# Cross products of the first stage accumulated over both fields in PSUM, and units 0 and 1 placed between them

## The chip, the cores and the metric

One core of a Trainium2 chip runs the whole program. The metric is the device time of one execution in microseconds; the time before is the median of 3 runs, 202.37 us (200.45 to 202.88).

## The reference, cut to what matters

```python
e = jnp.stack([tbl_f[ids[:, f]] for f in range(32)], axis=1)      # 512 x 32 fields x 64
prev_x, cin_outs = e, []
for W, b in ((W0, b0), (W1, b1)):                                  # W0: 128 x 32*32, W1: 128 x 32*128
    x_i = einsum('bmd,bhd->bmhd', e, prev_x).reshape(bsz, m * h, d)
    x_i = einsum('oc,bcd->bod', W, x_i) + b[None, :, None]
    cin_outs.append(x_i.sum(axis=2))
    prev_x = x_i
h = concatenate([concatenate(cin_outs, axis=1), dense_ctx], axis=1)   # 512 x (256 + 16)
h = maximum(h @ W_top1 + b_top1, 0); h = maximum(h @ W_top2 + b_top2, 0)
y = h @ W_top3
```

All data are float32. Only sums over the 64 dimensions of the second layer's result are wanted, so the kernel folds W1 and W0 into coefficients of products of three fields, and contracts these with sums of such products.

## The kernel before, in words

The weights' part comes first. `pair_product` (line 315) multiplies W1 for each of the 32 fields x (128 columns, float32) with the pair weights of W0: 212 columns each, into one of six PSUM banks (`W_BANKS`). ACT and DVE (a third of them) copy the results to `t_sb` as transposed coefficients (`copy_pairs`). `cross_product` (lines 326 and 328) then multiplies the same W1 of each x with cross weights: one matmul of 192 columns, one of 128. ACT copies each result, 320 columns, to the tile `coef` (`copy_cross`). DVE's `fold_near` and `fold_far` (`add_cross`, line 347) add these to the coefficients, each twice, as a product of two fields a and b gets a part from x = a and one from x = b: 70 additions. Then `transpose_coef` (line 400) turns 53 blocks of 128 x 128 in 14 groups over four banks, and `copy_coef` (ACT alone) brings them to `coef`.

The rows' part runs over 16 units of 32 rows. GpSimd gathers 8 x 128 table rows per unit, 128 gathers in all (line 616), into a buffer for four units; a gather of unit u waits for the transposes of unit u - 4. For each half g of a unit PE transposes the gathered rows (`transpose_rows`, line 187), ACT copies them to `xx` and the Gram columns to `prod` (`act_xx` line 268, `act_gram` line 276: in the text "fields in"), and DVE forms the products of fields (`products`, line 285, seven instructions). Then PE forms sums over the 64 dimensions in four groups v per unit (`t_group`): `narrow_group` (line 202) for unit 0, 64 instructions of 77 columns a group, and `wide_group` (line 217) for the rest, 32 instructions of 154 columns. Their results are copied to `t_sb` (`copy_t`): unit 0 by ACT in one instruction a group, unit 1 by ACT and DVE in halves, later units three quarters by ACT. `pack` has four DMAs on SP's queue move a part of `t_sb`. `contract` (line 448) multiplies `t_sb` of a block of two units with the Gram weights and with `coef`, in four parts of 42, 24, 24 and 32 instructions; part 0 of block 0 is the first that needs `coef`, and the last part needs the pack. `sum_z` (line 470) adds up a block, with 32 or 64 columns, and three top layers (lines 506, 517, 535, 552) end each 128 rows.

Each engine works through an order written out by hand. PE before: pair products, with the row transposes of unit 0's first half (0,0) among them; cross products with the transposes of (0,1), (1,0), (1,1) among them; narrow groups of unit 0; coefficient transposes with the transposes of (2,0); wide groups of unit 1 with the transposes of (2,1); then a loop from unit 2 on: contraction part, two groups, transposes of the next unit's half. DVE before: products of unit 0, the fold, products of unit 1, copies of unit 1, products of unit 2. In the loop ACT copies the groups of a half and then brings in the fields of the next unit's half; DVE copies a quarter and forms the next products.

A float32 matmul is two instructions on PE, each with its own weight load (64 loads and 64 matmuls each for the 32 matmuls of lines 326 and 328); a transpose is one.

Of the kernel before, what the change touches and what calls it, by code (L numbers as in the profile page):

```python
# [32 lines left out]
OUTER, INNER, SQUARE, NEXT = 0, 16, 24, 32  # L33
# [6 lines left out]
XS = QUART * WIDE_Z + QUART * HALF  # L40
# [9 lines left out]
NARROW = 1  # L50
# [7 lines left out]
def build(nc, table, ids, base, w1t, w0p, w0x, w0g, cin_b, top1, top1d, top2, top3, b_top, dense, out):  # L58
# [3 lines left out]
    with ExitStack() as ctx:  # L62
# [13 lines left out]
        coef = sb("coef", M * XS)  # L76
# [17 lines left out]
        cross = coef  # L94
# [22 lines left out]
        C_BANKS = (TOP, ACC, TG, TG + 1)  # L117
# [17 lines left out]
        w0_ready = sem("w0_ready")  # L135
        bias_ready = sem("bias_ready")
# [9 lines left out]
        fold_step = sem("fold_step")  # L146
# [10 lines left out]
        CROSS_BY = [0] * M  # L157
        W_BY = PAIR_BY + CROSS_BY
        V_GROUPS = -(-VCOLS // 4)
        COPIER = [0] * V_GROUPS  # L160
        FOLD_NEAR, FOLD_ALL = 10, 12
# [12 lines left out]
        def copier(group, p):  # L174
            return int(p == 1 and (group % 2 == 1 if 8 <= group < 4 * (ALL - 1) else group < 8 or group % 4 > 1))

        def copied(n, groups):
            return sum(copier(i, p) == n if i // 4 >= NARROW else p == n == 0 for i in range(groups) for p in range(2))

# [11 lines left out]
        def narrow_group(pe, u, v):  # L191

            g = v // 2
            p, x0 = prod[2 * (u % 2) + g], g * SUB // 2 * M
            for n in range(GROUP // 2):
                j = GROUP // 2 * (v % 2) + n
                x = x0 + j * M
                for k in range(2):
                    for e in range(2):
                        y = (4 * j + 2 * k + e) * COLS  # L200
                        for r in range(2):
                            last = pe.matmul(bank(TG + 2 * (v % 2) + r, n * COLS, COLS, 32 * (2 * e + k), M),  # L202
                                             xx[u % 2][D * r:D * (r + 1), x:x + M],
                                             p[D * r:D * (r + 1), y:y + COLS], start=True, stop=True)
            return last

        def wide_group(pe, u, v):
# [3 lines left out]
            for n in range(2):  # L211
                for i in range(2):
                    j = 4 * (v % 2) + 2 * i + n
                    x, y = x0 + j * M, 4 * j * COLS
                    for k in range(2):
                        for r in range(2):
                            last = pe.matmul(bank(TG + 2 * (v % 2) + r, 2 * n * COLS, 2 * COLS, 32 * (2 * i + k), M),  # L217
                                             xx[u % 2][D * r:D * (r + 1), x:x + M],
                                             p[D * r:D * (r + 1), y + 2 * k * COLS:y + 2 * (k + 1) * COLS],
                                             start=True, stop=True)  # L220
            return last

        def t_group(pe, u, v):
# [4 lines left out]
            for n in range(2):  # L228
                wait(pe, t_copied[n], copied(n, 4 * u + v - 1))
            last = (narrow_group if u < NARROW else wide_group)(pe, u, v)  # L230
            last.then_inc(t_done, 1)
# [5 lines left out]
        def copy_t(eng, copy, n, u, v):  # L237
# [6 lines left out]
            if u < NARROW:  # L244
                src = at(psum, (TG + 2 * (v % 2)) * BANK, [[1, COLS], [BANK, 2], [COLS, GROUP // 2]])
                dst = at(t_sb, t_at(u) + v * GROUP // 2, [[CHUNK, COLS], [SUB, 2], [1, GROUP // 2]])
                copy(dst, src).then_inc(t_copied[n], 1)
            for p in range(2 if u >= NARROW else 0):
                if copier(4 * u + v, p) != n:
                    continue  # L250
                for e in range(2):
                    src = at(psum, (TG + 2 * (v % 2)) * BANK + e * COLS, [[1, COLS], [BANK, 2], [2 * COLS, 2]], D * p, D)
# [25 lines left out]
        def products(dve, u, g):  # L278
# [13 lines left out]
            pairs(SQUARE, [[COLS, 2 * SUB], [1, QUART]], [[QUART, 2 * SUB], [1, QUART]], 0,  # L292
                  [[QUART, 2 * SUB], [1, QUART]], 0)
            pairs(NEXT, [[COLS, 2 * SUB], [1, 4]], [[QUART, 2 * SUB], [2, 4]], 0, [[QUART, 2 * SUB], [2, 4]], 1)
# [7 lines left out]
        def w_bank_free(pe, n):  # L302

            if n >= len(W_BANKS):
                by = W_BY[n - len(W_BANKS)]
                pe.wait_ge(u_copied[by], W_BY[:n - len(W_BANKS) + 1].count(by))

        def pair_product(pe, x):
# [5 lines left out]
            w_bank_free(pe, x)  # L314
# [4 lines left out]
        def cross_product(pe, x):  # L319

            if x == 0:
                pe.wait_ge(w0_ready, 2)
            w_bank_free(pe, M + x)
            q = x // QUART
            n, w = (M + x) % len(W_BANKS), w1_sb[:, x * O:(x + 1) * O]
# [11 lines left out]
        def copy_cross(eng, copy, x):  # L337
            eng.wait_ge(u_done, M + x + 1)
            copy(cross[:, x * XS:(x + 1) * XS],
                 bank(W_BANKS[(M + x) % len(W_BANKS)], 0, XS)).then_inc(u_copied[CROSS_BY[x]], 1)  # L340

        def add_cross(dve, col, block, field, dims, x, src, src_dims):

            dst = coef_t_at + col * 128 + M * block + field
# [618 lines left out]
```

## Time and profile before

| what | value |
|---|---|
| median of 3 runs | 202.37 us (200.45, 202.37, 202.88) |
| profiled execution | 200.66 us, span 198.5 us |
| granted TensorE clock, mean | 0.991 |
| PE, PE weight loads busy | 182.5 us, 157.5 us |
| DVE, ACT, GpSimd busy | 145.0, 145.6, 124.7 us |

Times in rows are microseconds from the span's start. PE is TensorE's matmul, PEld its weight load, which overlaps; a matmul's shown duration holds its passage through the array, so the pace of a stream is read from the starts. DVE is VectorE, ACT ScalarE, POOL GpSimd, SP the DMA queue's engine. Idle time stands behind a row in brackets, with what ended it.

### The profile page before, as it was taken

How to read it: one execution, taken by the hardware profiler on the slowest of the kernel's cores; microseconds unless marked ns; L12 is line 12 of the kernel's file. 1: busy time of each engine (PE TensorE's matmuls, PEld its weight loads, DVE VectorE, ACT ScalarE, POOL GpSimd, SP SyncE). 2: the span in 40 equal slices, each digit the busy share in tenths (PEclk: the TensorE clock that was granted, in tenths of full speed). 3: DMA queues.
4: the chain of work that ended last, by engine and by line, in shares of the span. 5: the costliest groups of instructions: out<-in, count | busy, mean ns of one | idle time of the engine just before them, and what ended most of it. 6: DMA issues, size and time to landing. Idle time of an engine off the chain costs nothing.

```text
span 198.5 us, 8905 instructions
## 1 busy us (share of the span) xinstructions
PE 182.5 (92%) x3815; PEld 157.5 (79%) x3815; DVE 145.0 (73%) x385; ACT 145.6 (73%) x366; POOL 124.7 (63%) x134
## 2 busy tenths in 40 slices
PE   6999999868679859999999999999999999997985
PEld 6999999757467638867888876788888888896984
DVE  2347969995599999699995779999675797573100
ACT  2588888559729986799778779979677788674433
POOL 3777778877777777777777777777777774000000
PEclk9999999999999996999999999999999999999999
DMA  6981110111142234516211411231141114010100
GB/s 171 341 312 25 26 29 20 33 25 26 30 73 48 73 79 84 126 45 166 48 30 30 79 30 30 45 69 31 30 81 31 30 30 76 0 33 4 28 3 0
DMA packets 16520, 12.26 MB, mean 62 GB/s; under 512 B 12513, under 2 KB 12897, under 8 KB 16482
## 3 DMA queue, kind: packets, MB, share of 16 engines
q1 hardware_dynamic: 12242, 7.44, 14.5%
q0 software_dynamic: 4096, 4.20, 10.1%
q8 instruction: 30, 0.49, 1.0%
q10 hardware_dynamic: 144, 0.07, 0.1%
q14 instruction: 8, 0.07, 0.1%
HBM read 9.59 MB, written 0.00 MB: 48 GB/s over the span
## 4 chain that ended last, share of the span: by engine, by line
PE 67%; ACT 17%; DVE 6%; issue 6%; DMA 2%; SPq 1%; POOL 0%; ACTq 0%; POOLq 0%
PE psum L448 20%; PE psum L217 12%; ACT t_sb L258 9%; PE psum L315 6%; PE psum L326 5%; PE psum L535 4%; PE psum L517 4%; DVE prod L285 4%; PE psum L328 4%; ACT coef L717 3%; PE psum L187 3%; DVE t_sb L254 2%; PE psum L626 2%; PE psum L202 2%; PE psum L506 2%
## 5 line engine op out<-in xcount | busy, mean ns | idle before, releaser
L616 POOL DMA_INDIRECT rows<-table,idx x128 | 124.0, 969 | 40.8 <-issue 38.1
L285 DVE TENSOR_TENSOR prod<-psum,xx 128x512 f32<-128x512 f32 (+2 forms) x224 | 89.7, 474 | 16.4 <-issue 7.8
L258 ACT ACTIVATE t_sb<-psum 64x308 f32<-64x308 f32 (+1 forms) x180 | 76.6, 425 | 21.7 <-PE psum L217 13.8
L448 PE MATMUL psum<-coef,t_sb 128*64 128x128 f32 (+1 forms) x954 | 53.9, 275 | 1.2 <-DMA t_sb<-t_sb 1.2
L448 PEld LDWEIGHTS psum<-coef,t_sb 128*64 128x64 f32 (+1 forms) x954 | 47.4, 131 | 4.9 <-issue 3.4
L217 PE MATMUL psum<-prod,xx 64*32 64x154 f32 x1920 | 42.7, 298 | 6.7 <-ACT coef L717 1.9
L217 PEld LDWEIGHTS psum<-prod,xx 64*32 64x32 f32 x1920 | 30.1, 106 | 14.4 <-issue 9.7
L254 DVE COPY t_sb<-psum 64x308 f32<-64x308 f32 x64 | 30.8, 481 | 7.7 <-PE psum L217 6.3
L717 ACT ACTIVATE coef<-psum 128x320 f32<-128x320 f32 (+2 forms) x46 | 19.9, 488 | 2.5 <-PE psum L328 0.6
L347 DVE TENSOR_TENSOR t_sb<-t_sb,coef 128x64 f32<-128x64 f32 (+6 forms) x70 | 16.3, 305 | 1.6 <-ACT coef L717 1.4
L268 ACT ACTIVATE xx<-psum 128x256 f32<-128x256 f32 x32 | 12.4, 388 | 4.8 <-PE psum L187 4.3
L326 PE MATMUL psum<-t_sb,w_sb 128*128 128x192 f32 x64 | 15.7, 327 | 0.0
L276 ACT ACTIVATE prod<-xx 128x256 f32<-128x256 f32 x32 | 14.0, 438 | 1.0
L717 ACT ACTIVATE t_sb<-psum 128x212 f32<-128x212 f32 x22 | 10.1, 543 | 6.1 <-PE psum L315 6.1
L187 PE MATMUL psum<-ident,rows 128*128 128x128 f32 x64 | 13.9, 300 | 0.0
L328 PE MATMUL psum<-t_sb,w_sb 128*128 128x128 f32 x64 | 12.3, 274 | 0.0
L315 PE MATMUL psum<-t_sb,w_sb 128*128 128x212 f32 x64 | 11.9, 344 | 0.0
L187 PEld LDWEIGHTS psum<-ident,rows 128*128 128x128 f32 x64 | 6.8, 143 | 6.1 <-issue 5.9
L315 PEld LDWEIGHTS psum<-t_sb,w_sb 128*128 128x128 f32 x64 | 11.5, 194 | 0.1
L448 PE MATMUL psum<-w0g_sb,t_sb 128*64 128x128 f32 (+1 forms) x144 | 10.1, 294 | 1.4 <-ACT t_sb L258 1.4
L328 PEld LDWEIGHTS psum<-t_sb,w_sb 128*128 128x128 f32 x64 | 11.3, 190 | 0.0
L448 PEld LDWEIGHTS psum<-w0g_sb,t_sb 128*64 128x64 f32 (+1 forms) x144 | 7.6, 140 | 3.9 <-ACT t_sb L258 2.2
(38 smaller groups left out, 122.8 us busy)
## 6 DMA issues: line engine op xcount, KB each, us to landing
rows<-table,idx POOLq DMA_INDIRECT x128
t_sb<-t_sb SPq DMA_DIRECT2D x28, 64.0 KB
w_sb<-w1t SPq DMA_DIRECT2D x3, 512.0 KB, 6.9
t_sb<-w0x SPq DMA_DIRECT2D x1, 768.0 KB, 9.8
w0g_sb<-w0g SPq DMA_DIRECT2D x1, 512.0 KB, 9.4
w_sb<-top SPq DMA_DIRECT2D x2, 256.0 KB
w_sb<-top SPq DMA_DIRECT2D x1, 512.0 KB
w_sb<-w1t SPq DMA_DIRECT2D x1, 384.0 KB, 4.5
```

What stands on the lines that cost most here:

```text
L187: last = pe.matmul(bank(XT[g], 128 * t, 128), rows[:, c:c + 2 * D], ident[:, :], is_transpose=True, start=True, stop=True)
L217: last = pe.matmul(bank(TG + 2 * (v % 2) + r, 2 * n * COLS, 2 * COLS, 32 * (2 * i + k), M), xx[u % 2][D * r:D * (r + 1), x:x + M], p[D * r ...
L254: last = copy(dst, src)
L258: copy_t(act, lambda o, i: act.activation(o, i, ACT.Copy), 0, u, v)
L285: return dve.tensor_tensor(at(p, col, out), at(psum, XT[g] * BANK + a, first), at(x, x0 + b, second), ALU.mult)
L315: pe.matmul(bank(W_BANKS[x % len(W_BANKS)], 0, 4 * VCOLS), w1_sb[:, x * O:(x + 1) * O], at(t_sb, w0p_at + x // HALF * 4 * VCOLS, [[1, 4 * ...
L326: pe.matmul(bank(W_BANKS[n], 0, QUART * WIDE_Z), w, at(t_sb, w0x_at + q * QUART * WIDE_Z, [[1, QUART * WIDE_Z]]), start=True, stop=True)
L328: pe.matmul(bank(W_BANKS[n], QUART * WIDE_Z, QUART * HALF), w, at(t_sb, w0x_at + (q ^ 1) * QUART * WIDE_Z + Z_HALF[q ^ 1], [[WIDE_Z, QUART ...
L347: return dve.tensor_tensor(at(t_sb, dst, dims), at(t_sb, dst, dims), at(cross, x * XS + src, src_dims), ALU.add)
L448: return pe.matmul(bank(ACC, half * O, O, j, width), t_sb[:, c:c + width], w, start=i < places, stop=i >= n - places, tile_position=(0, j))
L616: pool.indirect_dma_start(rows[:, c:c + D], None, table[:, :], bass.IndirectOffsetOnAxis(ap=idx[:, g:g + 1], axis=0))\
L717: return act.activation(o, i, ACT.Copy)
```

## The change

The cross products of the two fields of a pair are accumulated in PSUM. There are six steps: near steps for the four quarters q of the fields and far steps for the two halves k. A step fills two banks (`CROSS_BANKS`, alternating between two pairs of banks), and DVE adds the banks to the coefficients once, with 2 or 4 instructions; a step waits for the fold of the step two before it. The first two wait until all pair products are copied. The copies of cross products by ACT go, and 70 additions become 20.

The order of the squares and neighbour pairs among the coefficients is changed so that they are three in a row per pair of fields. Unit 0 takes the wide form. The groups and row transposes of units 0 and 1, and those of (2,0), stand between the steps, all their copies on ACT, in two banks. Coefficient transposes use six banks, and DVE copies every second group. Products of (2,0) move ahead of the last fold, and the transposes of (2,1) into the coefficient transposes.

```diff
-        C_BANKS = (TOP, ACC, TG, TG + 1)
+        C_BANKS = (TG + 2, TG + 3, ACC, TOP, TG, TG + 1)
...
-        COPIER = [0] * V_GROUPS
+        COPIER = [(n + 1) % 2 for n in range(V_GROUPS)]
+        NEAR_0, NEAR_1, FAR_0, NEAR_2, NEAR_3, FAR_1 = range(6)
+        CROSS_BANKS = ((TG + 2, TG + 3), (ACC, TOP))
...
-            return int(p == 1 and (group % 2 == 1 if 8 <= group < 4 * (ALL - 1) else group < 8 or group % 4 > 1))
+            return int(p == 1 and group >= 8 and (group % 2 == 1 if group < 4 * (ALL - 1) else group % 4 > 1))
...
+        def cross_bank(pe, step):
+
+            if step < 2:
+                pairs_copied(pe, M)
+            wait(pe, folded, step - 1)
+            return CROSS_BANKS[step % 2]
+
+        def near_product(pe, step, q, h):
+
+            outer, rest = CROSS_BANKS[step % 2]
+            w = w1_sb[:, (q * QUART + h) * O:(q * QUART + h + 1) * O]
+
+            def product(n, col, y, count, stride):
+                return pe.matmul(at(psum, n * BANK + col * WIDE_Z, [[stride * WIDE_Z, count], [1, WIDE_Z]]), w,
+                                 at(t_sb, w0x_at + (q * QUART + y) * WIDE_Z, [[1, count * WIDE_Z]]),
+                                 start=(h == 0 and (n == outer or col == 0)), stop=(h == QUART - 1 and (n == outer or col == NEAR - INNER - 1)))
+
+            i, m = h % 4, h // 4
+            if m == 0:
+                product(outer, 4 * i, 4, 4, 1)
+            else:
+                product(outer, i, 0, 4, 4)
+            if i < 2:
+                product(rest, 4 * m + 2 * i, 4 * m + 2, 2, 1)
+            else:
+                product(rest, 4 * m + i - 2, 4 * m, 2, 2)
+            n = 8 + 3 * (h // 2)
+            if h % 2 == 0:
+                return product(rest, n, h, 2, 1)
+            product(rest, n + 1, h - 1, 1, 1)
+            return product(rest, n + 2, h, 1, 1)
...
-            pe.matmul(bank(W_BANKS[n], 0, QUART * WIDE_Z), w,
-                      at(t_sb, w0x_at + q * QUART * WIDE_Z, [[1, QUART * WIDE_Z]]), start=True, stop=True)
-            pe.matmul(bank(W_BANKS[n], QUART * WIDE_Z, QUART * HALF), w,
-                      at(t_sb, w0x_at + (q ^ 1) * QUART * WIDE_Z + Z_HALF[q ^ 1], [[WIDE_Z, QUART], [1, HALF]]),
-                      start=True, stop=True).then_inc(u_done, 1)
...
+            for h in range(QUART):
+                x = HALF * k + QUART * part + h
+                w = w1_sb[:, x * O:(x + 1) * O]
+                if part == 0:
+                    last = pe.matmul(bank(banks[h // 4], h % 4 * 128, 128), w, at(t_sb, y0, [[WIDE_Z, QUART], [1, HALF]]),
+                                     start=(h % 4 == 0), stop=False)
+                else:
+                    for n in range(2):
+                        last = pe.matmul(at(psum, banks[n] * BANK + h * HALF, [[128, 4], [1, HALF]]), w,
+                                         at(t_sb, y0 + 4 * n * WIDE_Z, [[WIDE_Z, 4], [1, HALF]]),
+                                         start=False, stop=(h == QUART - 1))
...
+        def fold_near(dve, step, q):
+
+            dve.wait_ge(cross_done, step + 1)
...
             for z, f, n in near_parts(q):
...
+                add_cross(dve, OUTER, 16, block, f, outer * BANK + z, WIDE_Z, n)
+                last = add_cross(dve, INNER, NEAR - INNER, block, f, rest * BANK + z, WIDE_Z, n)
+            last.then_inc(folded, 1)
...
+                    last = add_cross(dve, NEAR + 1, FAR, 2 * e + (k ^ half), HALF * (1 - k),
+                                     CROSS_BANKS[step % 2][e] * BANK + half * FAR * HALF, HALF, HALF)
...
             if n == 0:
-                pe.wait_ge(fold_step, FOLD_NEAR)
+                pe.wait_ge(folded, NEAR_3 + 1)
+            if n in (C_BANKS.index(ACC), (NEAR + 1) // 4):
+                pe.wait_ge(folded, FAR_1 + 1)
+            if n == C_BANKS.index(TG):
+                pe.wait_ge(t_copied[0], copied(0, 8))
...
@@ PE
+            near_products(pe, NEAR_0, 0, 0, 2)
+            transpose_rows(pe, 0, 1)
+            near_products(pe, NEAR_0, 0, 2)
             pe.wait_ge(fills_ready, 1)
+            t_group(pe, 0, 0)
+            near_products(pe, NEAR_1, 1, 0, 5)
+            transpose_rows(pe, 1, 0)
+            t_group(pe, 0, 1)
+            near_products(pe, NEAR_1, 1, 5)
+            far_products(pe, FAR_0, 0, 0)
+            t_group(pe, 0, 2)
+            far_products(pe, FAR_0, 0, 1)
+            transpose_rows(pe, 1, 1)
+            t_group(pe, 0, 3)
+            near_products(pe, NEAR_2, 2)
+            t_group(pe, 1, 0)
+            near_products(pe, NEAR_3, 3, 0, 4)
+            t_group(pe, 1, 1)
+            near_products(pe, NEAR_3, 3, 4)
+            transpose_rows(pe, 2, 0)
+            far_products(pe, FAR_1, 1, 0)
+            t_group(pe, 1, 2)
+            far_products(pe, FAR_1, 1, 1)
+            t_group(pe, 1, 3)
             for n in range(V_GROUPS):
                 transpose_coef(pe, n)
+                if n == 8:
+                    transpose_rows(pe, 2, 1)
...
@@ DVE
+            pairs_copied(dve, M)
             products(dve, 0, 0)
+            fold_near(dve, NEAR_0, 0)
             products(dve, 0, 1)
+            fold_near(dve, NEAR_1, 1)
+            products(dve, 1, 0)
+            fold_far(dve, FAR_0, 0)
+            products(dve, 1, 1)
+            fold_near(dve, NEAR_2, 2)
...
+            fold_near(dve, NEAR_3, 3)
             products(dve, 2, 0)
+            fold_far(dve, FAR_1, 1)
+            for n in range(V_GROUPS):
+                if COPIER[n] == 1:
+                    copy_coef(dve, dve.tensor_copy, n)
             products(dve, 2, 1)
```

On SP the wait before the first top weights and the first pack is for the first far step in place of the last cross product.

## Rows read from the trace of the kernel before

**Rows 1.** The page's busy times: us (share of the span) xinstructions.

```profile
PE 182.5 (92%) x3815; PEld 157.5 (79%) x3815; DVE 145.0 (73%) x385; ACT 145.6 (73%) x366; POOL 124.7 (63%) x134
```

**Rows 2.** A window (us, busy by engine, PEclk, DMA); PEclk in 40 slices.

```profile
90.00:120.00 30.00, 29.86 (x708) 25.06 (x704) 24.43 (x59) 23.98 (x65) 22.69 (x25) 1.00 0.29 59
...
PEclk9999999999999996999999999999999999999999
```

**Rows 3.** Timeline of PE, 17 to 61 us: start, us, engine, line, operation.

```profile
17.73 0.49 PE L326 MATMUL psum<-t_sb,w_sb 128*128 128x192 f32 x2
18.05 0.38 PE L328 MATMUL psum<-t_sb,w_sb 128*128 128x128 f32 x2
18.27 0.38 PE L187 MATMUL psum<-ident,rows 128*128 128x128 f32 x2
...
42.30 0.29 PE L202 MATMUL psum<-prod,xx 64*32 64x77 f32 x2 [1.65 <-issue]
42.52 5.02 PE L400 MATMUL psum<-ident,t_sb 128*128 128x128 f32 x44
...
50.62 1.29 PE L217 MATMUL psum<-prod,xx 64*32 64x154 f32 x64 [1.88 <-ACT coef L717]
...
55.79 1.09 PE L448 MATMUL psum<-w0g_sb,t_sb 128*64 128x128 f32 x16 [1.42 <-ACT t_sb L258]
...
58.54 1.38 PE L217 MATMUL psum<-prod,xx 64*32 64x154 f32 x64
59.85 0.44 PE L187 MATMUL psum<-ident,rows 128*128 128x128 f32 x2
60.22 1.53 PE L448 MATMUL psum<-coef,t_sb 128*64 128x128 f32 x24
```

**Rows 4.** Timeline of ACT.

```profile
18.32 0.89 ACT L717 ACTIVATE t_sb<-psum 128x212 f32<-128x212 f32 x2
...
59.50 2.61 ACT L258 ACTIVATE t_sb<-psum 64x308 f32<-64x308 f32 x6 [3.76 <-PE psum L217]
62.13 0.39 ACT L268 ACTIVATE xx<-psum 128x256 f32<-128x256 f32 x1
```

**Rows 5.** Timeline: weight loads and matmuls of 32 and 128 columns.

```profile
187.24 0.52 PEld L470 LDWEIGHTS psum<-stack,acc_sb 128*128 128x128 f32 x4 [0.20 <-issue]
187.24 0.63 PE L470 MATMUL psum<-stack,acc_sb 128*128 128x32 f32 x4
...
101.99 0.53 PEld L517 LDWEIGHTS psum<-w_sb 128*128 128x128 f32 x4
...
102.10 0.61 PE L517 MATMUL psum<-w_sb 128*128 128x128 f32 x4
102.54 0.39 PE L506 MATMUL psum<-w_sb 128*128 128x128 f32 x2
```

**Rows 6.** Groups by line and form, 17 to 57 us: busy us, mean ns.

```profile
L347 DVE TENSOR_TENSOR t_sb<-t_sb,coef 128x256 f32<-128x256 f32 x20 | 7.3, 419 | 1.6 <-ACT coef L717 1.4
...
L285 DVE TENSOR_TENSOR prod<-psum,xx 128x512 f32<-128x512 f32 x13 | 8.4, 683 | 0.9 <-ACT xx L268 0.9
```

**Rows 7.** Timeline of DVE.

```profile
27.82 14.06 DVE L347 TENSOR_TENSOR t_sb<-t_sb,coef 128x256 f32<-128x256 f32 x61 [1.43 <-ACT coef L717]
...
62.60 2.81 DVE L285 TENSOR_TENSOR prod<-psum,xx 128x512 f32<-128x512 f32 x7 [0.44 <-issue]
```

**Rows 8.** Timeline of PE, 73 to 78 us.

```profile
73.22 0.76 PE L217 MATMUL psum<-prod,xx 64*32 64x154 f32 x32 [1.67 <-ACT t_sb L258]
...
76.08 1.91 PE L448 MATMUL psum<-w0g_sb,t_sb 128*64 128x128 f32 x16
```

**Rows 9.** The chain that ended last: start, us, what.

```profile
1.52 4.63 PE psum L626 x20
```

**Rows 10.** Timeline of POOL and of PE, unit 12's gathers and transposes.

```profile
130.41 0.94 POOL L616 DMA_INDIRECT rows<-table,idx  x1 [0.30 <-issue]
...
135.52 0.44 PE L187 MATMUL psum<-ident,rows 128*128 128x128 f32 x2
```

More of the change, by code:

```diff
@@ L174, in copier, with t_bank @@
         def copier(group, p):
-            return int(p == 1 and (group % 2 == 1 if 8 <= group < 4 * (ALL - 1) else group < 8 or group % 4 > 1))
+            return int(p == 1 and group >= 8 and (group % 2 == 1 if group < 4 * (ALL - 1) else group % 4 > 1))
         def copied(n, groups):
-            return sum(copier(i, p) == n if i // 4 >= NARROW else p == n == 0 for i in range(groups) for p in range(2))
+            return sum(copier(i, p) == n for i in range(groups) for p in range(2))
+        def t_bank(u, v):
+            return TG + (2 * (v % 2) if u > 1 else 0)
         def transpose_rows(pe, u, g):
@@ L189, in transpose_rows @@
             last.then_inc(xt_done, 1)
[L191 to L205, printed above, removed]
         def wide_group(pe, u, v):
@@ L228, in t_group @@
             for n in range(2):
[L229 to L231 removed]
+                wait(pe, t_copied[n], copied(n, 4 * u + v - (1 if u > 1 else 0)))
+            wide_group(pe, u, v).then_inc(t_done, 1)
         def t_half(pe, u, g):
@@ L243, in copy_t @@
             eng.wait_ge(t_done, 4 * u + v + 1)
[L244 to L248, printed above, removed]
+            for p in range(2):
                 if copier(4 * u + v, p) != n:
@@ new lines, in near_products, with far_products @@
+        def near_products(pe, step, q, first=0, end=QUART):
+            if first == 0:
+                cross_bank(pe, step)
+            if step == NEAR_0 and first == 0:
+                pe.wait_ge(w0_ready, 2)
+            for h in range(first, end):
+                last = near_product(pe, step, q, h)
+            if end == QUART:
+                last.then_inc(cross_done, 1)
+        def far_products(pe, step, k, part):
+            banks = CROSS_BANKS[step % 2] if part else cross_bank(pe, step)
+            q = 2 * k + 1 - part
+            y0 = w0x_at + q * QUART * WIDE_Z + Z_HALF[q]
+            for h in range(QUART):
[5 more added lines that the diff above has]
+                else:
+                    for n in range(2):
+                        last = pe.matmul(at(psum, banks[n] * BANK + h * HALF, [[128, 4], [1, HALF]]), w,
+                                         at(t_sb, y0 + 4 * n * WIDE_Z, [[WIDE_Z, 4], [1, HALF]]),
+                                         start=False, stop=(h == QUART - 1))
+            if part == 1:
+                last.then_inc(cross_done, 1)
@@ L335, in copy_pairs, with add_cross @@
             copy(at(t_sb, coef_t_at + x, [[M, 4], [128, VCOLS]]), src).then_inc(u_copied[PAIR_BY[x]], 1)
[L337 to L346, printed above, removed]
-            return dve.tensor_tensor(at(t_sb, dst, dims), at(t_sb, dst, dims),
-                                     at(cross, x * XS + src, src_dims), ALU.add)
+        def add_cross(dve, col, count, block, field, src, step, n):
+            dims = [[128, count], [1, n]]
+            out = at(t_sb, coef_t_at + col * 128 + M * block + field, dims)
+            return dve.tensor_tensor(out, out, at(psum, src, [[step, count], [1, n]]), ALU.add)
         def near_parts(q):
@@ L355, in near_parts @@
             return [(Z_HALF[q], HALF * (1 - k), HALF), (Z_QUART[q], HALF * k + QUART * (1 - e), QUART)]
[L357 to L359 removed]
+        def fold_near(dve, step, q):
+            dve.wait_ge(cross_done, step + 1)
+            outer, rest = CROSS_BANKS[step % 2]
+            block = 2 * (q % 2) + q // 2
             for z, f, n in near_parts(q):
[L361 to L371 removed]
```

163 lines of the change are left out of this document (40 added, 123 removed).

## The prediction

> **What bounds the kernel now.** I read the page's busy shares first. PE is busy 92% of the span, more than any other engine [rows 1], so the question is which stretch it waits in and which it fills. The windows answer the second half: from 90 to 120 us it is busy 29.86 of 30 us [rows 2], and later windows look alike. What is late when unit 2 begins is therefore late at the end, unless units 2 to 5 give it back. The change lies wholly before that point, so I take the start of the first contraction, at 55.79 us [rows 3], as the mark and work out where it will be.
>
> The PE timeline up to the mark shows the old order: cross products from 17.73 us, one x each 0.55 us (0.32 for 192 columns and 0.22 for 128, two instructions each), with row transposes between, until 36 us; narrow groups of unit 0; a wait of 1.65 us; 53 coefficient transposes from 42.52 us, 44 of them at 0.1105 us; unit 1; contraction at 55.79 us [rows 3]. The cross stage is bound by PE: it issues without a gap, while DVE's fold runs behind it and is done at 41.88 us [rows 7].
>
> **The change part by part.** *Cross products.* Per x there were two matmuls, four instructions: 128 instructions in all, 32 x 0.55 = 17.6 us. Afterwards a near step has, for each of 8 h, one product of 96 columns, one of 48, and for even h one more of 48, for odd h two of 24. That is 4 x 3 + 4 x 4 = 28 matmuls, 56 instructions. A far step has 8 matmuls of 128 columns and 16 of 64: 48 instructions. Four near and two far steps make 4 x 56 + 2 x 48 = 320 instructions. The columns do not change (before 32 x 320 = 10,240; after 4 x 8 x 192 + 2 x (8 x 128 + 16 x 64) = 10,240), but the number of weight loads goes from 128 to 320, each of 128 columns of float32.
>
> So the sum hangs on what an instruction with a full weight load and few columns costs. The trace has four such in a row in sum_z, with 32 columns: their loads last 0.52 us together. Four loads of the first top layer, with 128 columns, last 0.53 us [rows 5]. A quarter of the columns, the same time: the load sets the pace, not the columns. Four in 0.44 us (102.10 to 102.54) is 0.11 us, and I take 0.112 us each. Loads are not left out where two matmuls share weights: the two products of one x share theirs today, and each of their four instructions has its own load in the counts. The bounds: below, columns alone, from 192 columns in 0.165 us, which is 0.86 ns a column: a near step 16 x 0.083 + 24 x 0.041 + 16 x 0.021 = 2.65 us, a far step 16 x 0.112 + 32 x 0.055 = 3.55 us, together 17.7 us. Above, every instruction at the low clock, as the 20 of the warm-up in 4.63 us [rows 9], 0.23 us each: 73.6 us. I take 320 x 0.112 = 35.8 us, because the rows with 32 columns are the nearest; the ends are kept for the range.
>
> Two rules of the Trainium skill's page "TensorE: Matmul & The Clock Gate" disagree here. Its table in "Back-to-back issue gap" gives a matmul of 1 to 64 columns about 60 cycles, 25 ns; by that and its formula for more columns the 320 would be near 10.3 us, an estimate. Its section "LDWEIGHTS (loading the stationary operand)" gives a load of P columns P/1.2 ns, 107 ns for 128, which speaks against cutting matmuls up; that sum would be 34 us. The trace sides with the second: 0.11 us at 32 columns as at 128.
>
> *Start.* The first near step waits for all pair copies, because its banks are those of the pairs. ACT ends the last at 18.32 + 0.89 = 19.21 us [rows 4]; before, x = 0 began at 17.73. PE stands for 1.5 us, with everything of it queued behind. So 19.2.
>
> *Groups of units 0 and 1.* Eight wide groups. Two take 59.85 - 58.54 = 1.31 us, 0.66 each; alone between 128-wide matmuls each also pays changes of tile shape: a pair of transposes between such changes takes 0.37 us instead of 0.22 [rows 3]. I take 0.8 each, 6.4 us. The narrow form of unit 0 goes with the old order.
>
> *Transposes.* Five pairs of row transposes, 5 x 0.22 = 1.1. The coefficient transposes stay 53 x 0.1105 = 5.9 us; with six banks and two copying engines they run at PE's pace, where ACT alone stretched the stage to 50.62 us, 8.1 after its start [rows 3]. The copy of 512 columns on DVE is not shown; its ends are the DVE rows of 256 and of 512, 0.42 and 0.68 us [rows 6]. I take 0.68, the one that reads PSUM: seven make 4.8 us, under PE's 5.9. At 0.42 nothing changes either, as PE sets the pace.
>
> *Waits added on PE.* Each step waits for the fold two before it, and everything on PE queues behind it. The fold reads PSUM: 384 and 480 elements for a near step, 4 x 256 for a far one. The price of such an addition from PSUM is not shown: 256 elements took 0.42 us from SBUF, and the products read 512 from PSUM in 0.68, which is less for each. I take the dearer, so 864/256 x 0.42 = 1.4 us and 1.7 us, with products of 2.8 us between, the cheaper a sixth less [rows 6, 7]. A step lasts 5.4 to 6.3 us on PE and the fold has one whole step in which to finish: hidden, 4 x 1.4 + 2 x 1.7 = 9 us. Without that cover each would cost its 1.4 to 1.7. Groups wait for ACT's copies of the group before, 4 x 0.43 = 1.7 us [rows 4], against 3 us or more of matmuls between groups: hidden. The fifth coefficient group waits for the copies of the last group of unit 1, 1.85 us after it, where PE arrives after 1.77: 0.1. The last coefficient copy before the contraction: 0.35.
>
> *Sum.* 19.2 + 35.8 + 6.4 + 1.1 + 5.9 + 0.1 + 0.35 = 68.9 us for the mark, 13.1 us behind 55.79.
>
> *What follows the mark.* DVE now has products (2,0) behind it, which before ran during the first contraction. That is worth nothing: the next products, of (3,0), started at 62.60, when ACT's xx of 62.13 was there, which stood behind ACT's six copies from 59.50, which stood behind group (2,0) on PE at 58.54, 2.75 us behind the mark [rows 3, 4, 7]. The chain is counted from the mark and moves with it. From there DVE runs without a gap until PE becomes the bound. SP's first pack moves to the copies of unit 1, ahead of the mark, and its users stand 12 us behind it. POOL waits for the transposes of four units before; the tightest, of (3,0), come near 73 us (59.85 + 13.1), and the 57th gather, which needs them, stands at 130.41 - 43 x 1.25 (0.94 and 0.30 idle) = 76.7 [rows 10]. So 13.1 us reach the end: 200.66 (the profiled execution; span 198.5 and 2.2 around it) + 13.1 = 213.8. The median of the runs is 1.7 above the profiled one; I add half of that, as I don't know whether it stays: **214.5 us**.
>
> **Rivals.** *Columns set the pace (the other side).* If consecutive products with the same weights hid their loads, the cross stage would take 17.7 us, the mark would come at 50.7, 5.1 early, and the time would be 196.4. It decides from 0.071 us a mean instruction ((35.8 - 13.1)/320): under that the kernel gains. For it: the columns are the same and PE waits less. Against: rows 5. Nor could it gain much more: gather 100, the last that the transposes of (12,0) need, ends at 131.35 and they stand at 135.52 [rows 10], 4.2 us less the landing; so 196 to 199. Chance 0.08. (The table in the Trainium skill's page "TensorE: Matmul & The Clock Gate", section "Back-to-back issue gap", is a rule of this kind.)
> *In between.* Loads partly hidden, some 0.085 us a mean instruction: mark 4.5 late, 206. Chance 0.08.
> *The clock.* Small products use the array for less than half the time (24 columns are 0.02 of 0.112 us). The granted clock is at 9 tenths or more in all of the forty slices but one, 74.4 to 79.4 us, where it is 6, so most of that slice passed at the lower level, 1.2 GHz: PE had stood idle for 1.67 us, and 16 instructions of a contraction soon after show 1.91 us where the first 16 show 1.09 [rows 2, 3, 8]. If half of the 320 ran at the lower level, at 0.23 as in rows 9, 160 x 0.118 = 19 us more: 233. Against: after the idle 1.65 us ahead of 42.30 and 1.88 ahead of 50.62 the slices show no fall, and the new stage has instructions without a gap. Chance 0.10.
> *The forecast*, with waits of 2 us that I missed, or the clock's dip near 76 us gone (0.8 us on those 16 instructions, perhaps as much again beside them): 0.74, own range 211 to 219.
>
> **How the numbers follow.** Two per cent of 202.37, 198.3 to 206.4, is about what a measurement tells from no change. Faster: 0.05 of the first rival. Within: the rest of it and most of the second, 0.08. Slower: 0.87. The range, 207 to 222, holds the forecast, a part of the second rival and a clock lost for a short while.
>
> **What would show it.** Right: 320 cross instructions at 0.112 us from about 19.2 us on; the first contraction near 69; DVE and ACT idle over half of 20 to 60 us; from there the old intervals, 13 us later. Wrong: near-step instructions at 0.05 us or a mark before 60 (columns); clock windows under 1.00 between 20 and 60 (clock); PE idle ahead of a near or far step (the folds); intervals between later contractions shorter than before (given back).

## The result, and the profile after

The changed kernel is slower: 213.31 us, the median of 10 runs (211.56 to 228.16), against 201.3 of the kernel before in 10 runs beside it. The ratio is 1.060, 95% interval 1.055 to 1.065. Three of the ten runs took 226 to 228 us at a mean granted clock of 0.92 to 0.93; the ratio leaves them out, and no trace shows where in the kernel they lost the clock. The profiled execution took 213.35 us, span 211.5, which is 12.7 and 13.0 more than the one of before.

The timeline of PE in the changed kernel, from the first near step to the first contraction:

```profile
19.70 1.74 PE L309 MATMUL psum<-t_sb,w_sb 128*128 128x96 f32 x14 [1.34 <-ACT t_sb L733]
21.29 0.42 PE L186 MATMUL psum<-ident,rows 128*128 128x128 f32 x2
21.54 4.77 PE L309 MATMUL psum<-t_sb,w_sb 128*128 128x96 f32 x42
26.24 0.75 PE L200 MATMUL psum<-prod,xx 64*32 64x154 f32 x32
26.92 4.00 PE L309 MATMUL psum<-t_sb,w_sb 128*128 128x96 f32 x34
...
34.24 2.03 PE L348 MATMUL psum<-t_sb,w_sb 128*128 128x128 f32 x16
36.21 0.76 PE L200 MATMUL psum<-prod,xx 64*32 64x154 f32 x32
36.89 3.79 PE L352 MATMUL psum<-t_sb,w_sb 128*128 128x64 f32 x32
...
41.52 6.43 PE L309 MATMUL psum<-t_sb,w_sb 128*128 128x96 f32 x56
47.88 0.76 PE L200 MATMUL psum<-prod,xx 64*32 64x154 f32 x32
...
62.16 0.75 PE L200 MATMUL psum<-prod,xx 64*32 64x154 f32 x32
62.85 4.47 PE L407 MATMUL psum<-ident,t_sb 128*128 128x128 f32 x36
...
67.37 2.02 PE L407 MATMUL psum<-ident,t_sb 128*128 128x128 f32 x17
70.11 1.09 PE L455 MATMUL psum<-w0g_sb,t_sb 128*64 128x128 f32 x16 [0.72 <-ACT coef L733]
71.01 1.69 PE L455 MATMUL psum<-coef,t_sb 128*64 128x128 f32 x26
72.63 1.29 PE L200 MATMUL psum<-prod,xx 64*32 64x154 f32 x64
```

L309 is a near step's product, L348 and L352 are the two parts of a far step, L200 a group, L186 row transposes, L407 coefficient transposes, L455 the contraction. A row that merges several forms names the first. Read it by starts: a near step that nothing interrupts runs from 41.52 to 47.88, 56 instructions in 6.36 us. PE waits once, 1.34 us ahead of 19.70, and then not again until the copies of the last coefficients. Between these two points the answer to [rows 3] is a stream of loads. The groups by form give the counts (count, busy us, mean ns; a mean holds the passage through the array and is no pace):

```profile
L309 PE MATMUL psum<-t_sb,w_sb 128*128 128x48 f32 x96 | 14.7, 262 | 0.0
L309 PE MATMUL psum<-t_sb,w_sb 128*128 128x96 f32 x64 | 13.9, 299 | 1.3 <-ACT t_sb L733 1.3
...
L309 PE MATMUL psum<-t_sb,w_sb 128*128 128x24 f32 x64 | 9.4, 266 | 0.0
L352 PE MATMUL psum<-t_sb,w_sb 128*128 128x64 f32 x64 | 7.6, 276 | 0.0
...
L348 PE MATMUL psum<-t_sb,w_sb 128*128 128x128 f32 x32 | 4.0, 278 | 0.0
```

96 + 64 + 64 products in L309, 64 in L352 and 32 in L348 are the 320 that were counted. At 0.11 us each, the products of 24, 48 and 96 columns of a near step run at the pace that [rows 5] showed for 32 and for 128. DVE and ACT stand idle beside them: in the next rows of DVE each fold waits for PE (the answer to [rows 7], where the fold had 61 instructions without a gap), and ACT waits the same way for groups.

```profile
26.34 1.12 DVE L367 TENSOR_TENSOR t_sb<-t_sb,psum 128x384 f32<-128x384 f32 x2 [3.85 <-PE psum L309]
...
34.44 1.25 DVE L367 TENSOR_TENSOR t_sb<-t_sb,psum 128x256 f32<-128x256 f32 x4 [4.26 <-PE psum L309]
...
40.71 1.42 DVE L367 TENSOR_TENSOR t_sb<-t_sb,psum 128x256 f32<-128x256 f32 x4 [2.30 <-PE psum L352]
...
62.27 1.42 DVE L367 TENSOR_TENSOR t_sb<-t_sb,psum 128x256 f32<-128x256 f32 x4 [2.60 <-PE psum L352]
```

The windows of the stretch (us, busy of PE, PEld, DVE, ACT and POOL, PEclk, DMA) have PE at 10.00 of 10, DVE at 3.8 to 5.8 and ACT at 3.6 to 4.3:

```profile
30.00:40.00 10.00, 10.00 (x141) 9.23 (x140) 4.16 (x12) 4.09 (x10) 7.56 (x9) 1.00 0.13 29
40.00:50.00 10.00, 10.00 (x142) 9.32 (x140) 5.79 (x18) 3.61 (x9) 7.56 (x9) 1.00 0.14 29
50.00:60.00 10.00, 10.00 (x141) 9.36 (x140) 3.84 (x9) 4.26 (x11) 7.56 (x9) 1.00 0.13 29
```

The page's clock in 40 slices is the answer to [rows 2]. No slice of the new stretch lost the clock; it drops, for a part of two slices (84.6 to 95.2 us), only after the contraction has begun, as before:

```profile
PEclk9999999999999999889999999999999999999999
```

After the mark the chain that was counted from it is there again, where [rows 4, 7] had 59.50, 62.13 and 62.60. On ACT the six copies and the xx behind them:

```profile
73.55 2.61 ACT L236 ACTIVATE t_sb<-psum 64x308 f32<-64x308 f32 x6 [3.85 <-PE psum L200]
76.18 0.38 ACT L246 ACTIVATE xx<-psum 128x256 f32<-128x256 f32 x1
```

and on DVE the products of (3,0), 0.47 us behind that xx as before:

```profile
76.65 2.81 DVE L263 TENSOR_TENSOR prod<-psum,xx 128x512 f32<-128x512 f32 x7 [1.67 <-issue]
```

### The profile page after: what moved, and what is told of

It is laid out like the page before. It is cut to its first block, busy times and chain, and to the rows that moved or that the text cites. A ratio compares the mean times of both kernels' runs of the same rounds, so it can differ in the third digit from the quotient of the medians.

```text
span 211.5 us, 8976 instructions
## 1 busy us (share of the span) xinstructions
PE 199.7 (94%) x3879; PEld 173.9 (82%) x3879; DVE 137.2 (65%) x334; ACT 137.9 (65%) x347; POOL 121.6 (57%) x134
## 4 chain that ended last, share of the span: by engine, by line
PE 70%; ACT 13%; DVE 6%; issue 4%; DMA 4%; SPq 1%; ACTq 0%
PE psum L455 18%; PE psum L200 13%; PE psum L309 12%; ACT t_sb L236 8%; PE psum L287 5%; PE psum L542 4%; PE psum L352 4%; PE psum L524 3%; PE psum L186 3%; DVE prod L263 3%; DMA w_sb<-w1t 2%; DVE t_sb L232 2%; PE psum L513 2%; PE psum L477 2%; PE psum L348 2%
## 5 line engine op out<-in xcount | busy, mean ns | idle before, releaser
L623 POOL DMA_INDIRECT rows<-table,idx x128 | 120.9, 945 | 41.7 <-issue 38.1
L236 ACT ACTIVATE t_sb<-psum 64x308 f32<-64x308 f32 x200 | 84.0, 420 | 35.9 <-PE psum L200 32.9
L455 PE MATMUL psum<-coef,t_sb 128*64 128x128 f32 (+1 forms) x954 | 53.7, 275 | 0.8 <-DMA t_sb<-t_sb 0.8
L455 PEld LDWEIGHTS psum<-coef,t_sb 128*64 128x64 f32 (+1 forms) x954 | 47.0, 131 | 4.6 <-issue 3.4
L200 PE MATMUL psum<-prod,xx 64*32 64x154 f32 x2048 | 45.4, 298 | 4.2 <-DVE prod L263 1.7
L200 PEld LDWEIGHTS psum<-prod,xx 64*32 64x32 f32 x2048 | 31.5, 106 | 11.9 <-issue 9.9
L232 DVE COPY t_sb<-psum 64x308 f32<-64x308 f32 x56 | 26.9, 481 | 4.4 <-PE psum L200 3.4
L309 PEld LDWEIGHTS psum<-t_sb,w_sb 128*128 128x128 f32 x224 | 25.5, 192 | 2.9 <-ACT t_sb L733 1.7
L309 PE MATMUL psum<-t_sb,w_sb 128*128 128x48 f32 (+2 forms) x224 | 26.2, 274 | 1.3 <-ACT t_sb L733 1.3
L367 DVE TENSOR_TENSOR t_sb<-t_sb,psum 128x256 f32<-128x256 f32 (+5 forms) x20 | 7.6, 436 | 22.3 <-PE psum L309 17.4
L246 ACT ACTIVATE xx<-psum 128x256 f32<-128x256 f32 x32 | 12.3, 384 | 12.7 <-PE psum L186 12.1
L186 PE MATMUL psum<-ident,rows 128*128 128x128 f32 x64 | 14.0, 301 | 0.0
L287 PE MATMUL psum<-t_sb,w_sb 128*128 128x212 f32 x64 | 12.3, 348 | 0.1
L287 PEld LDWEIGHTS psum<-t_sb,w_sb 128*128 128x128 f32 x64 | 11.6, 195 | 0.4 <-DMA w_sb<-w1t 0.4
L186 PEld LDWEIGHTS psum<-ident,rows 128*128 128x128 f32 x64 | 7.0, 147 | 5.9 <-issue 5.7
L455 PE MATMUL psum<-w0g_sb,t_sb 128*64 128x128 f32 (+1 forms) x144 | 9.7, 292 | 0.7 <-ACT coef L733 0.7
L455 PEld LDWEIGHTS psum<-w0g_sb,t_sb 128*64 128x64 f32 (+1 forms) x144 | 7.5, 140 | 2.6 <-ACT coef L733 0.9
L361 DVE COPY t_sb<-psum 128x212 f32<-128x212 f32 x10 | 5.2, 524 | 6.7 <-PE psum L287 6.7
L524 PE MATMUL psum<-w_sb 128*128 128x128 f32 x64 | 9.3, 275 | 0.0
```

What stands on the lines that cost most here:

```text
L186: last = pe.matmul(bank(XT[g], 128 * t, 128), rows[:, c:c + 2 * D], ident[:, :], is_transpose=True, start=True, stop=True)
L200: last = pe.matmul(bank(t_bank(u, v) + r, 2 * n * COLS, 2 * COLS, 32 * (2 * i + k), M), xx[u % 2][D * r:D * (r + 1), x:x + M], p[D * r:D * ...
L232: last = copy(dst, src)
L236: copy_t(act, lambda o, i: act.activation(o, i, ACT.Copy), 0, u, v)
L246: act.activation(xx[u % 2][:, x0:x0 + SUB // 2 * M], bank(XT[g], 0, SUB // 2 * M), ACT.Copy).then_inc(xx_ready, 1)
L287: pe.matmul(bank(W_BANKS[x % len(W_BANKS)], 0, 4 * VCOLS), w1_sb[:, x * O:(x + 1) * O], at(t_sb, w0p_at + x // HALF * 4 * VCOLS, [[1, 4 * ...
```

## The experiments

Each was measured beside runs of the kernel before on its chip; ratios are to that kernel, in brackets the 95% interval. The theory is that the stretch before the first contraction is bound by PE, and PE by the number of its weight loads. The rivals: columns set the pace, or the folds and waits of the new order do. A third one is tested by no run: every product has one load, so a fixed price of an instruction and the price of its load change together in all of them. Against it stand rows of the same trace: 16 instructions of the contraction, with 128 moving columns and 64 stationary ones, go from 70.11 to 71.01, 0.056 us each. They use another tile shape, so this is an argument and no test; "loads" below means instructions, each with its load of 128 columns.

**More columns at the same number of loads.** The near products into the second bank all become 96 columns wide.

```diff
             def product(n, col, y, count, stride):
+                begin, end = h == 0, h == QUART - 1
+                if n == rest:
+                    t = turn[0]
+                    turn[0] += 1
+                    col, y, count, stride = 4 * (t % 5), 0, 4, 1
+                    begin, end = t == 0, t == 19
...
-                                 start=(h == 0 and (n == outer or col == 0)), stop=(h == QUART - 1 and (n == outer or col == NEAR - INNER - 1)))
+                                 start=begin, stop=end)
```

> The changed kernel with the same 56 instructions in a near step, but the products of 24 and 48 columns made 96 wide; the second bank then holds other sums, so the near coefficients beyond the outer 16 are not the reference's. Columns of a near step 2688 instead of 1536. Theory (weight loads set the pace): nothing, first contraction at 70.1 within 0.4, 213.3. Rival (columns set the pace, 0.86 ns each and instruction): 4 x 1152 x 2 x 0.86 ns = 7.9 us more, 221.

Measured: 213.32 us, ratio 1.064 (1.058 to 1.070). From the timeline of PE in this kernel:

```profile
41.78 6.49 PE L316 MATMUL psum<-t_sb,w_sb 128*128 128x96 f32 x56
48.20 0.75 PE L200 MATMUL psum<-prod,xx 64*32 64x154 f32 x32
...
70.41 1.09 PE L462 MATMUL psum<-w0g_sb,t_sb 128*64 128x128 f32 x16 [0.72 <-ACT coef L740]
```

The undisturbed near step lasts from 41.78 to 48.20, 6.42 us instead of 6.36, with 1152 columns more in its 28 products, and the contraction begins at 70.41. That columns set the pace, up to 96, is out.

**The same columns in fewer loads.**

```diff
-            i, m = h % 4, h // 4
...
-            product(rest, n + 1, h - 1, 1, 1)
-            return product(rest, n + 2, h, 1, 1)
+            b = outer if h < 4 else rest
+            return pe.matmul(bank(b, h % 2 * QUART * WIDE_Z, QUART * WIDE_Z), w,
+                             at(t_sb, w0x_at + q * QUART * WIDE_Z, [[1, QUART * WIDE_Z]]),
+                             start=(h % 4 == 0), stop=(h % 4 == 3))
...
-                last = add_cross(dve, INNER, NEAR - INNER, block, f, rest * BANK + z, WIDE_Z, n)
+                last = add_cross(dve, INNER, 16, block, f, rest * BANK + z, WIDE_Z, n)
```

> The changed kernel with one product of 192 columns per h in place of three or four with the same 192 columns together; the fold reads 16 in place of 20 columns of the second bank. The near coefficients are not the reference's. Theory (weight loads): a near step 16 x 0.165 = 2.6 us instead of 56 x 0.112 = 6.3, four steps 14.5 us less, first contraction near 56, 199 to 200.5. Rival (columns): the columns are the same, no change, 213.3. Rival (folds and the waits of the new order): the steps shrink, but waits for the folds appear on PE and less than half of the 14.5 us is won, over 206.

Measured: 200.43 us, ratio 1.000 (0.996 to 1.004).

```profile
34.55 2.87 PE L314 MATMUL psum<-t_sb,w_sb 128*128 128x192 f32 x16
37.35 0.75 PE L200 MATMUL psum<-prod,xx 64*32 64x154 f32 x32
...
40.00 0.76 PE L200 MATMUL psum<-prod,xx 64*32 64x154 f32 x32 [0.39 <-ACT t_sb L236]
...
56.43 1.09 PE L445 MATMUL psum<-w0g_sb,t_sb 128*64 128x128 f32 x16 [0.72 <-ACT coef L723]
```

A near step takes 34.55 to 37.35, 2.80 us. Everything else of the new order is still there, its folds and waits too (a fold reads 16 instead of 20 columns of the second bank), and the loss is gone: 0.060 of the ratio is 12 us, of the 14.5 that the loads were counted at. The one wait that is new on PE in the stretch is 0.39 us, for ACT's copies, none for a fold.

**Loads alone, in the old order.** The kernel before, each cross product cut into halves.

```diff
+            for i in range(2):
+                pe.matmul(bank(W_BANKS[n], 4 * i * WIDE_Z, 4 * WIDE_Z), w,
+                          at(t_sb, w0x_at + (q * QUART + 4 * i) * WIDE_Z, [[1, 4 * WIDE_Z]]), start=True, stop=True)
...
+            last.then_inc(u_done, 1)
```

> The kernel before, with its order and its fold, but each cross product cut in two halves (96 and 96, 64 and 64 columns): 256 weight loads instead of 128, the same columns and results. Theory (weight loads): 256 x 0.112 = 28.7 us instead of 17.6, 11.1 more, all of it at the end: 212 against 201 of the kernel before, ratio 1.055. Rival (columns, or the new order and its waits): no change, ratio 1.00.

Measured: ratio 1.046 (1.040 to 1.052), 9.2 us on 200, where 1.055 was expected. The cross products of its timeline:

```profile
20.78 0.64 PE L327 MATMUL psum<-t_sb,w_sb 128*128 128x96 f32 x4
21.25 0.58 PE L330 MATMUL psum<-t_sb,w_sb 128*128 128x64 f32 x4
21.67 0.64 PE L327 MATMUL psum<-t_sb,w_sb 128*128 128x96 f32 x4
```

One x from 20.78 to 21.67, 0.89 us instead of 0.55: eight loads of 0.111. The granted clock of this execution was 1.00 here, and fell only behind the cross products (0.83 from 50 to 60 us, 0.976 over the span). The cross products, with the three pairs of transposes among them, take 29.2 us (18.88 to 48.08) instead of 18.4 (17.73 to 36.09), so 10.8 of the 11.1 us arrive there. The direction and most of the size are there without any part of the change; where 1.6 of them are won back before the end is open.

**The fold twice.** Twenty more additions on DVE, into a part of `coef` that is not in use yet.

```diff
+            dve.tensor_tensor(at(coef, twice[0], [[1, count * n]]), out, at(psum, src, [[step, count], [1, n]]), ALU.add)
+            twice[0] += count * n
             return dve.tensor_tensor(out, out, at(psum, src, [[step, count], [1, n]]), ALU.add)
```

> The changed kernel with every addition of the fold issued twice (the first time into a part of coef that is not in use yet): DVE has 20 additions more, some 7.6 us, all ahead of the first contraction. Theory (the folds lie beside PE's stream): only the last fold shows, as PE stands right behind it: 0 to 1.5 us more, 213.3 to 215. Rival (the folds that PE waits for set the pace): most of the 7.6 us, 219 or more.

Measured: 214.99 us, ratio 1.066 (1.056 to 1.075), against 1.060: of 7.6 us about a sixth (0.006 x 200 = 1.2), with intervals that overlap. The timeline shows where it sits:

```profile
63.28 1.09 PE L411 MATMUL psum<-ident,t_sb 128*128 128x128 f32 x8
65.49 3.28 PE L411 MATMUL psum<-ident,t_sb 128*128 128x128 f32 x28 [1.12 <-DVE t_sb L371]
...
71.57 1.09 PE L459 MATMUL psum<-w0g_sb,t_sb 128*64 128x128 f32 x16 [0.72 <-ACT coef L737]
```

Groups 0 and 1 of the coefficients, then PE waits 1.12 us for the last fold; ahead of the near and far steps there is no wait for a fold. (Of the 1.46 us by which this contraction is later than 70.11, 0.43 are a later start of the first step.) The folds of the change were hidden.

**The start.** The first near step waits only for the pairs in its banks.

```diff
-                pairs_copied(pe, M)
+                pairs_copied(pe, M if step else 28)
...
+            pairs_copied(pe, M)
             pe.wait_ge(fills_ready, 1)
             t_group(pe, 0, 0)
```

> The changed kernel, but the first near step waits only for the pair copies up to x = 27, the last that lie in its two banks; the first group waits for all. Theory (the stretch is bound by PE's stream of 320 weight loads): the step begins near 18.5 us instead of 19.70, the first contraction near 68.9 instead of 70.11, the time 1.2 us under the changed kernel's, some 212. Rival (folds or copies set the pace of the stretch): the start moves and the contraction does not, 213.3.

Measured: 211.17 us, ratio 1.052 (1.046 to 1.058), 1.5 us less by the ratios.

```profile
18.39 1.64 PE L309 MATMUL psum<-t_sb,w_sb 128*128 128x96 f32 x14
...
68.59 1.09 PE L455 MATMUL psum<-w0g_sb,t_sb 128*64 128x128 f32 x16 [0.72 <-ACT coef L734]
```

1.31 us earlier at the start and 1.52 at the contraction (70.11 before): nothing between holds it back.

**Fewer loads with the reference's results.** In a group of four fields the ten sums are laid out in the bank so that each h reaches its four by one access pattern of two strides; a bf16 matmul with zeros opens the bank, and the fold takes the sums apart. The early start is in it.

```diff
-            if i < 2:
-                product(rest, 4 * m + 2 * i, 4 * m + 2, 2, 1)
...
+            first, step1, step0 = ((0, 4, 1), (1, 6, 1), (4, -1, 3), (5, 1, 3))[i]
+            return pe.matmul(at(psum, rest * BANK + (10 * m + first) * WIDE_Z,
+                                [[step1 * WIDE_Z, 2], [step0 * WIDE_Z, 2], [1, WIDE_Z]]), w,
+                             at(t_sb, w0x_at + (q * QUART + 4 * m) * WIDE_Z, [[1, 4 * WIDE_Z]]),
+                             start=False, stop=(h == QUART - 1))
...
+            if first == 0:
+                pe.matmul(bank(CROSS_BANKS[step % 2][1], 0, (NEAR - INNER) * WIDE_Z), zeros[:, 0:128], zeros[:, 0:(NEAR - INNER) * WIDE_Z],
+                          start=True, stop=False)
...
+                for m in range(2):
+                    add(INNER + 4 * m, [(2, 2), (1, 2)], 10 * m + 4, (3, 1))
+                for n1 in range(2):
+                    last = add(SQUARE + 3 * n1, [(6, 2), (1, 3)], 3 * n1, (10, 1 + 2 * n1))
```

> The reference's results with fewer loads: in a near step the products into the second bank become one of 96 columns for each h (the sums in another order in the bank, which is first filled with zeros by one bf16 matmul; the fold of a part takes 5 additions instead of 2), 32 loads and 0.25 us instead of 56 loads; and the early start. Theory (weight loads): 4 x (6.3 - 3.85) = 9.8 us and the start's 1.3 less than the changed kernel, first contraction near 59, ratio to the kernel before 1.060 - 0.055 = 1.005. Rival (folds and waits of the new order): DVE has 18 additions more and PE waits for them, ratio over 1.02.

Measured: 201.31 us, ratio 1.008 (1.003 to 1.013), 1.005 expected; the first contraction begins at 58.90. With all its sums in PSUM the kernel is thus no faster than the one before.

```profile
58.90 1.09 PE L464 MATMUL psum<-w0g_sb,t_sb 128*64 128x128 f32 x16 [0.72 <-ACT coef L744]
```

**Far steps without sums in PSUM.** Besides, each half of a far step goes to banks of its own as eight products of 128 columns; DVE adds them, the second half in eight pieces. Groups (1,2) and (1,3), the transposes and the products of (2,0), the banks of the coefficient transposes and the split of their copies were moved as well, so that the step from the kernel above is not the loads' alone.

```diff
+                last = pe.matmul(bank(banks[h // 4], h % 4 * 128, 128), w1_sb[:, x * O:(x + 1) * O],
+                                 at(t_sb, y0, [[WIDE_Z, QUART], [1, HALF]]), start=(h % 4 == 0), stop=(h % 4 == 3))
...
+                    for n in range(2):
+                        out = at(t_sb, coef_t_at + (NEAR + 1 + 4 * n) * 128 + M * block + HALF * (1 - k),
+                                 [[QUART * 128, 2], [128, 4], [1, HALF]])
+                        src = at(psum, banks[n] * BANK + (4 * e + 2 * half) * HALF, [[HALF, 2], [128, 4], [1, HALF]])
```

> As the kernel with merged near products and early start, and each far step as two steps without sums in PSUM: 16 products of 128 columns a field half instead of 8 of 128 and 16 of 64, 32 loads instead of 48, added to the coefficients by 12 additions instead of 4; ACT copies nine of fourteen coefficient groups. 192 loads in all. Theory: 2 x 16 x 0.112 = 3.6 us less than that kernel where the folds stay hidden, ratio to before 0.987; up to 1.5 us of it lost where a far step (1.8 us) is shorter than its fold (2.3), 0.995. Rival (DVE is the bound by now): no gain over the kernel with merged near products.

Measured: 198.32 us, ratio 0.986 (0.981 to 0.992): faster than both kernels, 1.4% less than the one before. From its page, the clock:

```profile
PEclk9999999999999999999999999999999999999999
```

and from its timeline of PE, the first contractions of blocks 0 and 2:

```profile
55.58 1.09 PE L467 MATMUL psum<-w0g_sb,t_sb 128*64 128x128 f32 x16 [0.58 <-ACT coef L747]
...
90.70 1.09 PE L467 MATMUL psum<-w0g_sb,t_sb 128*64 128x128 f32 x16
```

and from the kernel before, the first contraction of block 2:

```profile
92.42 1.09 PE L448 MATMUL psum<-w0g_sb,t_sb 128*64 128x128 f32 x16
```

It has 192 loads (and four of bf16 zeros); the contraction begins at 55.58, 3.3 us ahead of the kernel above and about as early as in the kernel before (55.79), and its span is 196.3 us. So of 2.2 us of span 2.0 are won behind the mark: in this profile no slice of the clock falls, and the first two blocks take 35.1 us (55.58 to 90.70) instead of 36.6 (55.79 to 92.42). That accounts for 1.5; the rest is open. Not all of this is the new order's, as some executions of the kernel before keep the clock too. At a granted clock of 1.00 three runs of this kernel took 197.4 to 198.2 us and four of the kernel before 198.0 to 199.4; at 0.991 it was 198.5 to 198.7 against 200.1 and more. At an equal clock the gain is thus some 1 to 2 us.

**One part of the change alone.** The kernel before, two of its last four coefficient groups copied by DVE.

```diff
-        COPIER = [0] * V_GROUPS
+        COPIER = [int(n > 9 and n % 2 == 0) for n in range(V_GROUPS)]
```

> The kernel before with one part of the change alone: two of the last four coefficient groups are copied by DVE instead of ACT. Theory: ACT's copies end the coefficient stage there at 50.6 us, DVE is busy with products of unit 1 until 47.3; two copies of 0.5 us fewer, so 0.5 to 1.0 us less, ratio 0.995 to 0.998. Rival (the stage is PE's or the fold's): no change.

Measured: 199.83 us, ratio 0.994 (0.990 to 0.998), about as expected. The second copier is at most a small gain in the old order; it is other parts of the change that cost.

The kernels side by side:

| kernel | order | weight loads of the cross products | ratio |
|---|---|---|---|
| before | old | 128 | 1 |
| before, halves | old | 256 | 1.046 |
| changed, 192 columns an h (other sums) | new | 160 | 1.000 |
| merged near products, far steps apart, early start | new | 192 | 0.986 |
| merged near products, early start | new | 224 | 1.008 |
| changed, early start | new | 320 | 1.052 |
| changed | new | 320 | 1.060 |
| changed, more columns (other sums) | new | 320 | 1.064 |

Within the new order the ratio follows the loads, not the columns; the 160 of the third line lie above the 192 of the fourth, as 64 of them have 192 columns (0.165 us in place of 0.112), they lack the early start, and the fourth's order differs in more than its loads.

## Why the prediction was right, point by point

The time came out 1.2 us under the forecast, and the mark 1.2 us over it, by terms that went both ways. The price of a load and the path were right. That 13.0 us of span stand beside the forecast 13.1 is in part luck: the mark was 1.2 us too late, and 1.3 us came back behind it.

*Start*, 19.2: 19.70. ACT's copies ended 0.45 us later in this execution; its page shows pair products (L287) waiting 0.4 us for the transfer of W1. The early-start run shows that this term is paid in full.

*Cross products and groups*, 35.8 + 6.4 = 42.2: from 19.70 to 62.85 are 43.15 us; less four pairs of row transposes (1.15) leaves 42.0. From start to start a group takes 0.68, 5.4 in all, and the products 36.6, or 0.114 an instruction; but a part of this belongs to the groups. The last product ahead of a group takes 0.20 us to the group's start (47.68 to 47.88) and the first behind it 0.19 to the next (48.56 to 48.75), instead of 0.11:

```profile
47.68 0.27 PE L309 MATMUL psum<-t_sb,w_sb 128*128 128x24 f32 x1
...
48.75 0.35 PE L309 MATMUL psum<-t_sb,w_sb 128*128 128x96 f32 x2
```

With these two changes of shape a group costs 0.85, near the 0.8 of the estimate, and a product 0.11. The choice of 0.112 from the rows of 32 columns, against 0.055 by columns, was the step that decided the sign, and the runs with more columns and with fewer loads show it. Of the Trainium skill's page "TensorE: Matmul & The Clock Gate", the section "LDWEIGHTS (loading the stationary operand)", 107 ns for 128 columns, agrees with this. The prediction set the table in its section "Back-to-back issue gap" against it, 25 ns for up to 64 columns; by that section's own words the table's gaps leave the weight load out, so the two do not disagree, and a sum by the table alone was no forecast for products that each have a load.

*Coefficient stage with its waits*, 5.9 + 0.2 for the last pair of rows + 0.1 + 0.35: 62.85 to 70.11, 7.3 us. The first 36 transposes ran at 0.119, and the wait for the last copies was 0.72 instead of 0.35.

*Folds hidden*: shown by the run with the doubled fold. A near fold cost 1.1 to 1.3 us, a far one 1.4.

*What follows the mark*: the chain through ACT stood again between group and products. That products (2,0) lie ahead of the mark was argued to be worth nothing; group (2,0) began 2.52 us behind the mark (70.11 to 72.63) instead of 2.75, so some 0.2 us may be theirs. Of the mark's 14.3 us only 13.0 reached the end. 0.5 came back in the first two blocks, to the first contraction of block 2:

```profile
106.27 1.09 PE L455 MATMUL psum<-w0g_sb,t_sb 128*64 128x128 f32 x16
```

These are 36.2 us (70.11 to 106.27) against 36.6, at a granted clock of 0.95 in both, so it is not the clock. 0.3 were lost again in the next blocks, and 1.2 came back from the contraction at 161.81 on (147.65 before), where PE's wait for the last pack's DMA, for one, was 0.76 instead of 1.20 us. The chain was taken to move with its mark to the last; it does within a tenth. What shortened the last blocks was not tested. POOL, which the prediction saw at the 57th gather at 76.7, came to it at 73.3 and waited 1.23 us for the transposes of (3,0):

```profile
74.56 0.94 POOL L623 DMA_INDIRECT rows<-table,idx  x1 [1.23 <-PE psum L186]
```

Its last gather starts at 163.2 all the same, ahead of the 165.4 of before.

*The median*: 0.85 us were added because the three runs shown lay above the profiled execution. In ten runs the median of before was 201.3, 0.6 over its profile, and that of the changed kernel, 213.31, lay on its profile's 213.35, so the addition was not needed.

*Rivals*: columns are excluded, and a fold as the bound too. The clock held through the stretch in the one execution that was profiled; more is not shown. The clock rival's 0.23 us came from the warm-up of [rows 9], in which no row shows a lowered clock; where the fall is on record, 16 instructions of a contraction took 1.65 us (90.16 to 91.81) instead of 0.90, so a factor near two is borne out.

## What to carry to other kernels

Count weight loads before columns: a float32 matmul with 128 stationary columns cost 0.11 us for each of its two instructions whether it moved 24 columns or 128, so splitting products to let PSUM do the sums gave 12 us away, although the columns were the same and DVE and ACT had less to do. Laying the near sums out so that one product covers them took most of the loss back, with the early start (1.008); a gain (0.986) came only when the far sums were left to DVE, which stood idle, as well. And a profile shows the price in advance, if one looks for the instruction with the fewest columns under a full load.

## What was not expected of the hardware

GpSimd's gathers run at 0.94 us. In the kernel before nine of those between 12 and 50 us took 0.99 to 2.28 us, seven of them from 30.75 to 42.7 us, while DVE's fold ran with both operands in SBUF. (The other two, at 14.96 and 25.64, lie beside another such addition and the fold's first nine.) In the changed kernel, whose fold reads one operand from PSUM, the longest of the 128 took 1.10. The view of the gathers' line (least, median and greatest ns, first and last start), in the kernel before:

```profile
L616 POOL DMA_INDIRECT rows<-table,idx x128: 940/944/2282, 3.6 to 165.4; - x128
```

then in the changed one:

```profile
L623 POOL DMA_INDIRECT rows<-table,idx x128: 940/944/1097, 3.6 to 163.2; - x128
```

All kernels of the study fall into the same two classes: the gathers together take 123.9 to 124.7 us in the three of the old order, whose fold reads SBUF, and 120.9 to 121.6 in the seven of the new one. The Trainium skill's page "SBUF — State Buffer", section "SBUF: two separate sides", gives a rule of this form: a DVE instruction with two inputs in SBUF and a GpSimd operation that reads SBUF shut each other out of a shared port. The rows agree with it, but no run changes the place of the operands alone, so the cause is not shown. On PE nothing of it shows here: the transposes of (2,0) and (2,1) follow without a gap in both kernels.
